# A fused attention and experts kernel: another order for the prologue and the first tile, and identity transposes on TensorE before the first expert product

**Profiler page.** How to read it: one execution, slowest core, us unless ns; L and a number is a source line. 1 busy time by engine, 2 the same in 40 slices (tenths; PEclk the granted TensorE clock), 3 DMA queues, 4 the chain that set the end, 5 groups by cost and what they waited for, 6 DMA issues and landing times.

```text
span 890.9 us, 15894 instructions
## 1 busy us (share of the span) xinstructions
PE 870.0 (98%) x4872; PEld 814.9 (91%) x4872; DVE 635.6 (71%) x1943; ACT 224.7 (25%) x566; POOL 127.8 (14%) x335
## 2 busy tenths in 40 slices
PE   6689999999999999999999999999999999999998
PEld 5689999999999999999999999999999999999996
DVE  6878868767586786767777577775768767576674
ACT  5522312213131221213112131221322212121131
POOL 5221111211011110111112011110111211011100
PEclk9699999999999999999999999999999999999999
DMA  9836514053141632425224351324415052141302
GB/s 313 300 121 169 152 58 137 28 162 122 56 126 39 170 103 62 120 63 174 84 63 121 107 172 40 94 77 130 151 51 144 28 154 76 37 97 40 94 25 95
DMA packets 68194, 96.96 MB, mean 109 GB/s; under 512 B 10905, under 2 KB 34105, under 8 KB 67874
## 3 DMA queue, kind: packets, MB, share of 16 engines
q1 hardware_dynamic: 59106, 86.79, 31.6%
q10 hardware_dynamic: 9024, 9.44, 4.7%
HBM read 77.07 MB, written 19.14 MB: 108 GB/s over the span
## 4 chain that ended last, share of the span: by engine, by line
issue 65%; PE 21%; POOLq 9%; POOL 3%; DVE 1%; DMA 0%; SPq 0%; ACT 0%; DVEq 0%; ACTq 0%
PE psQ L1336 12%; PE psM L1440 2%; POOLq L600 2%; POOLq L620 2%; PE psO L1440 2%; POOLq L623 2%; PE psQ L1440 1%; POOL limit L603 1%; POOLq L617 1%; POOLq L602 1%; POOLq L625 1%; PE psO L1282 1%; POOL pow_out L626 1%; POOL pow_tmp L616 1%; DMA MASK<-in_mask 0%
## 5 line engine op out<-in xcount | busy, mean ns | idle before, releaser
L1336 PE MATMUL psQ<-Wqkv_hi,hT_hi 128*128 128x384 f32 (+1 forms) x1024 | 351.4, 343 | 1.4 <-DVE hT_lo L896 1.4
L1336 PE MATMUL psQ<-Wqkv_lo,hT_hi 128*128 128x384 f32 (+1 forms) x1024 | 347.1, 339 | 0.0
L1336 PE MATMUL psQ<-Wqkv_hi,hT_lo 128*128 128x384 f32 (+1 forms) x1024 | 346.9, 339 | 0.0
L1033 DVE SCALAR_TENSOR_TENSOR acc<-psQ,RW,acc 128x192 f32<-128x192 f32 x448 | 164.6, 410 | 114.9 <-PE psQ L1336 112.2
L1336 PEld LDWEIGHTS psQ<-Wqkv_hi,hT_hi 128*128 128x128 f32 x1024 | 193.6, 189 | 7.6 <-DVE hT_lo L896 1.8
L1336 PEld LDWEIGHTS psQ<-Wqkv_lo,hT_hi 128*128 128x128 f32 x1024 | 193.6, 189 | 4.5
L1336 PEld LDWEIGHTS psQ<-Wqkv_hi,hT_lo 128*128 128x128 f32 x1024 | 193.2, 189 | 0.0
L615 POOL TENSOR_TENSOR pow_tmp<-b_mv,eps 128x1 f32<-128x1 f32 x32 | 8.3, 258 | 665.5 <-DVE b_mv L986 665.5
L852 ACT ACTIVATE mixedT_hi<-spread 128x512 fp32r<-128x512 f32 x64 | 40.5, 632 | 188.9 <-DVE spread L1207 144.5
L1440 PE MATMUL psO<-Wo_hi,mixedT_hi 128*128 128x512 f32 x120 | 51.6, 430 | 0.2 <-DVE mixedT_lo L1195 0.2
L1440 PE MATMUL psO<-Wo_hi,mixedT_lo 128*128 128x512 f32 x120 | 47.2, 393 | 0.0
(11 more groups left out here) (206 smaller groups left out, 1305.2 us busy)
## 6 DMA issues: line engine op xcount, KB each, us to landing
X<-in_x SPq DMA_DIRECT2D x32, 256.0 KB, 3.0
x_scratch<-X SPq DMA_DIRECT2D x32, 256.0 KB, 2.1
spread<-gates_scratch ACTq DMA_DIRECT2D x16, 512.0 KB, 6.4
resid<-x_scratch SPq DMA_DIRECT2D x32, 256.0 KB, 4.6
out<-resid SPq DMA_DIRECT2D x32, 256.0 KB, 2.4
merge_hi<-merge_scratch SPq DMA_DIRECT2D x28, 256.0 KB, 2.8
merge_lo<-merge_scratch SPq DMA_DIRECT2D x28, 256.0 KB, 3.2
spread<-gates_scratch SPq DMA_DIRECT2D x14, 512.0 KB, 6.5
```

The source lines that it names most:

```text
L1033: dve.scalar_tensor_tensor(out=acc[e][:], in0=src, scalar=w, in1=acc[e][:], op0=ALU.mult, op1=ALU.add).then_inc(expert_added, 1)
L1336: last = pe.matmul(psQ[g % 4][:, 0:first_col(g) + PW], a[:, c * P:(c + 1) * P], w[:, c, E + g * PW - first_col(g):E + (g + 1) * PW], start ...
```

**Starting point.**

- median of three runs: 891.56 us (890.25 to 892.92)
- the profiled execution's own time: 892.66 us
- its span in the trace: 890.9 us
- TensorE matmuls (PE): busy 870.0 us, 98% of the span
- VectorE (DVE): busy 635.6 us, 71%
- ScalarE (ACT): busy 224.7 us, 25%
- GpSimd (POOL): busy 127.8 us, 14%
- expert products (L1336): 3,072 matmuls, 343, 339 and 339 ns on average

**Task.**

```python
# step 1: cross-attention onto the context, turned, and merged along the sequence
scores = einsum('bqd,bkd->bqk', layernorm(x), ctx) / sqrt(512)
scores = where(mask, -1e9, scores)
atted  = swapaxes(softmax(scores) @ ctx, -1, -2)
x = x + einsum('bdl,ol->bdo', atted, W_merge) + b_merge
# step 2: experts, gated for each row
h  = layernorm(x)
rw = gating(h, sim_matrix, gates)          # 16 weights for each row
q  = einsum('bte,bted->btd', rw, einsum('btc,ecd->bted', h, q_proj))   # k, v alike
attn  = softmax(causal(q @ k.T / 8)) @ v
mixed = attn[:, :, None, :] * rw[..., None]
x = x + einsum('bted,edc->btc', mixed, o_proj)
```

**Change tried.**

- TensorE runs `keep_busy`, transposes of the identity into a PSUM bank that nobody reads, in groups of 16, 4 (five times), 3 (four times), 20 and 10, ahead of the first expert product.
- Prologue order: the score of tile n+1 is exponentiated ahead of the high half of tile n's merge matrix; the low half of G comes before the gate matrix and the moments of tile 4; the second context is turned after the first X2 sum and not before the last G sum; the low half of weight 0 is made whole, after `normalise(0)`; that of weight 1 comes after the turned rows.
- The power for the layer norm of rows 0 and 1 takes its padded variance from VectorE, so GpSimd has one operation ahead of it and not two and a drain. The low half of the bias moves from GpSimd to VectorE; the sum of squares of the gate matrix moves from TensorE (four matmuls, now one) to GpSimd.
- First tile: VectorE does a slot's gates and expert sums before its weight half; weights 4 to 7 are made in slots 0 to 3; `normalise(1)` comes in slot 3 and not 4, `low_rows(1)` in slot 4. The score of tile 5 leaves slot 4 for slot 6; its rows go to a buffer of their own and its later steps are spread to slots 7 and 9.

```diff
@@ -77,6 +77,7 @@
 WO_AT = {9 + 2 * n: n for n in range(8)}
 WO_LOAD_AT = {5: 0, 11: 1}
 RESID_SLOT = 25
+BUSY = {"ctx": 16, "score": 4, "G": 3, "stats": 20, "rows": 10}
 
 
 class Seq:
...
@@ -240,6 +241,7 @@
         bias_f, bias_lo, bias_hi = spare_wo[0:1, 3, :], merge[1][0:1, :], kT_lo[0:1, :]
         x_first = [X2[:], resid[0][:], resid[1][:], spare_wo[:, 6, :], spare_wo[:, 5, :]]
         xt_first = [XT[0][:], XT[1][:], probs[0][:], probs[1][:], spare_wo[:, 4, :]]
+        x_next, xt_next = spare_wo[:, 7, :], probs[0][:]
         merge_first = ([mixedT[n // 2][:, n % 2 * 2:n % 2 * 2 + 2, :].rearrange("p c l -> p (c l)") for n in range(4)],
                        [qkT[:, 0, :], qkT[:, 1, :]] + [v[:].rearrange("p t r d -> p (t r d)") for v in V])
         scratch = [spread[:, 2 * n:2 * n + 2, :].rearrange("p a l -> p (a l)") for n in range(2)]
...
@@ -523,10 +527,12 @@
                 keep_x2(0)
                 load_slice(0, 1)
                 load_x2(1)
-                load_xt(0, 1)
+                sp.wait_ge(x1_max_ready, TILES)
+                sp.dma_start(xt_next, turned(X1_LEAD)).then_inc(xt_in, 16)
+                sp.dma_start(x_next, row(x, X1_LEAD)).then_inc(x1_in, 16)
+                sp.dma_start(MASK[:, 1, :], row(mask, X1_LEAD)).then_inc(x1_in, 16)
                 for _ in range(10):
-                    n = moves.step()
-                load_x1(X1_LEAD, 1, n)
+                    moves.step()
                 for n in range(TILES):
                     sp.wait_ge(merge_lo, n + 1)
                     for part in range(2):
...
                     pool.tensor_tensor(x1_scale[p][:], x1_var[p][:], neg_half[:, 0:1], ALU.pow
                                        ).then_inc(x1_scale_ready, 1)
 
-                def powers(t, p):
+                def powers(t, p, padded=False):
 
 
                     pool.wait_ge(stats_ready, t + 1)
-                    pool.tensor_tensor(pow_tmp[:, 0:1], mv[:, 1:2], eps[:], ALU.add)
-                    pool.tensor_scalar(pow_tmp[:, 1:2], mv[:, 1:2], float(D), None, ALU.mult)
-                    pool.drain()
+                    if not padded:
+                        pool.tensor_tensor(pow_tmp[:, 0:1], mv[:, 1:2], eps[:], ALU.add)
+                        pool.tensor_scalar(pow_tmp[:, 1:2], mv[:, 1:2], float(D), None, ALU.mult)
+                        pool.drain()
                     pool.tensor_tensor(pow_out[p][:, 0:1], pow_tmp[:, 0:1], neg_half[:, 0:1], ALU.pow
                                        ).then_inc(pow_done, 1)
+                    if padded:
+                        pool.tensor_scalar(pow_tmp[:, 1:2], mv[:, 1:2], float(D), None, ALU.mult)
                     pool.drain()
                     for _ in range(2):
                         pool.tensor_tensor(pow_tmp[:, 1:2], pow_tmp[:, 1:2], pow_out[p][:, 0:1], ALU.mult)
...
                         pool.wait_ge(x1_max_ready, n - 1)
                     limits(n, n, n % 2)
                     x1_power(n, n % 2)
-                    if n == 0:
-                        pool.memset(causal_f, 0.0).then_inc(pool_init, 1)
-                        pool.wait_ge(pool_init, 6)
-                        pool.affine_select(out=causal_f, in_=causal_f, compare_op=ALU.is_ge, fill=CAUSAL_FILL,
-                                           base=0, pattern=[[-1, P]], channel_multiplier=1).then_inc(pool_init, 1)
+                    if n == 1:
+                        pool.wait_ge(ld_sim, 16)
+                        pool.tensor_tensor(sim_sq, sim_f, sim_f, ALU.mult)
+                        for width in (2, 1):
+                            pool.drain()
+                            last = pool.tensor_tensor(sim_sq[:, 0:width, :], sim_sq[:, 0:width, :],
+                                                      sim_sq[:, width:2 * width, :], ALU.add)
+                        last.then_inc(sim_squared, 1)
+                    if n == TILES - 1:
                         pool.iota(rev[:], pattern=[[-1, E]], base=E, channel_multiplier=0,
                                   allow_small_or_imprecise_dtypes=True).then_inc(pool_init, 1)
-                    if n == 1:
-                        pool.wait_ge(ld_sim, 16)
-                        pool.tensor_tensor(sim_sq, sim_f, sim_f, ALU.mult).then_inc(sim_squared, 1)
-                        pool.wait_ge(bias_made, 1)
-                        pool.tensor_tensor(bias_lo, bias_f, bias_hi.bitcast(F32), ALU.subtract).then_inc(bias_made, 1)
-                    if n == TILES - 1:
                         pool.wait_ge(sim_floored, 1)
                         pool.tensor_tensor(sim_rn, sim_ss, half_e, ALU.pow).then_inc(sim_rooted, 1)
                 pool.wait_ge(ld_x[TILES], 32)
                 pool.wait_ge(x1_max_ready, TILES - 1)
                 limits(TILES, TILES, 0)
                 x1_power(TILES, 0)
-                powers(0, 0)
+                powers(0, 0, padded=True)
+                pool.memset(causal_f, 0.0).then_inc(pool_init, 1)
+                pool.wait_ge(pool_init, 7)
+                pool.affine_select(out=causal_f, in_=causal_f, compare_op=ALU.is_ge, fill=CAUSAL_FILL,
+                                   base=0, pattern=[[-1, P]], channel_multiplier=1).then_inc(pool_init, 1)
 
                 def body(b, qkv, lead):
...
@@ -753,36 +768,36 @@
                 moves.step()
                 x1_exp(0, 0)
                 x1_high(0, 0, 0, 0)
-                merge_high(0)
                 moves.step()
                 x1_exp(1, 1)
+                merge_high(0)
                 x1_high(1, 1, 1, 0)
+                moves.step()
+                x1_exp(2, 0)
                 merge_high(1)
+                x1_high(2, 2, 0, 0)
+                moves.step()
+                x1_exp(3, 1)
+                merge_high(2)
+                x1_high(3, 3, 1, 0)
+                merge_high(3)
                 act.wait_ge(ld_gates, 16)
                 act.activation(gate_e, gate_e, ACT.Exp, scale=-1.0).then_inc(gate_e_made, 1)
-                moves.step()
-                x1_exp(2, 0)
-                merge_high(2)
-                x1_high(2, 2, 0, 0)
-                merge_high(3)
+                act.wait_ge(dve_init, 1)
+                slice_high(0)
                 act.wait_ge(ld_ctx[1], 16)
                 centre(ctx_first[1], centre_dump, 1)
-                moves.step()
-                x1_exp(3, 1)
-                x1_high(3, 3, 1, 0)
-                act.wait_ge(dve_init, 1)
-                copy_ctx(whole=ctx_f[1])
-                slice_high(0)
                 G_high(0)
                 w_high(0)
                 act.wait_ge(sim_normed, 1)
                 act.activation(simn[0], sim_f, ACT.Copy).then_inc(sim_hi, 1)
                 moves.step()
-                for g in range(1, 5):
+                w_high(1)
+                copy_ctx(whole=ctx_f[1])
+                w_high(2)
+                copy_rows(0)
+                for g in range(3, 7):
                     w_high(g)
-                copy_rows(0)
-                w_high(5)
-                w_high(6)
                 slice_high(1)
                 w_high(7)
 
...
@@ -979,11 +993,15 @@
                     dve.tensor_tensor(X2[:], psT[moves.bank()][:], X2[:], ALU.add).then_inc(moved_lo, 1)
                     return n
 
-                def row_stats(n):
+                def row_stats(n, padded=False):
                     dve.wait_ge(moved_lo, n)
                     dve.bn_stats(stats[:], X2[:])
                     dve.drain()
-                    dve.bn_aggr(mv[:], stats[:]).then_inc(stats_ready, 1)
+                    last = dve.bn_aggr(mv[:], stats[:])
+                    if padded:
+                        dve.drain()
+                        last = dve.tensor_scalar(pow_tmp[:, 0:1], mv[:, 1:2], LN_EPS, None, ALU.add)
+                    last.then_inc(stats_ready, 1)
 
                 def normalise(t, p):
                     dve.wait_ge(pow_done, t + 1)
...
                 dve.wait_ge(ld_x[2], 16)
                 x1_moments(2, 0, x_first[2])
                 x1_invert(0, 0)
+                x1_limit(1, 1)
                 x1_low(0, 0, 0)
-                x1_limit(1, 1)
-                dve.wait_ge(sim_summed, 1)
-                dve.tensor_scalar(sim_ss, psM[:, 0:E], NORM_FLOOR ** 2, None, ALU.max).then_inc(sim_floored, 1)
                 dve.wait_ge(ld_x[3], 16)
                 x1_moments(3, 1, x_first[3])
                 x1_invert(1, 1)
+                x1_limit(2, 0)
                 x1_low(1, 1, 1)
-                x1_limit(2, 0)
                 merge_low(0)
                 x1_invert(2, 0)
+                dve.wait_ge(att_lo, 2)
+                x1_limit(3, 1)
+                x1_low(2, 2, 0)
                 merge_low(1)
-                x1_low(2, 2, 0)
-                x1_limit(3, 1)
+                dve.wait_ge(sim_summed, 1)
+                dve.tensor_scalar(sim_ss, psM[:, 0:E], NORM_FLOOR ** 2, None, ALU.max).then_inc(sim_floored, 1)
+                x1_invert(3, 1)
```

(123 more changed lines are left out.)

2 lines of the change are left out of this document (added).

**Estimate beforehand.** The prediction took TensorE, busy for 98% of the span, to bound the kernel. Its terms, 3.0 + 2.2 + 3.5 - 2.8 = 5.9 us gained, gave 885.6 us, with a range of 883.2 to 888.8.

**After the run.** The edit hardly moved the run time (-0.27%).

The changed kernel takes 889.34 us (median of seven runs, 888.75 to 890.65) against 892.5 us for the kernel before, measured beside it (seven runs, 890.25 to 893.65). The ratio is 0.9973 with a 95% interval of 0.9961 to 0.9985: 2.4 us faster, 1.3 to 3.5 (the medians alone are 3.2 us apart). The profiled execution took 888.75 us, the fastest of the seven, with a span of 887.0 us; that of the kernel before took 892.66 us. So the two traces lie 3.9 us apart, more than the kernels.

What follows compares the result with a forecast made beforehand.

Steps and rivals of the forecast that it cites:

- The first product 3.0 us earlier: Ahead of the first expert product: shorter TensorE waits move its start from 31.76 us to near 28.7, about 3 us gained.
- 1.0 was counted: Prologue: VectorE starts on the low half of G behind less other work, about 1 us gained.
- 0.9 was counted, for the shorter GpSimd path: Prologue: the shorter GpSimd path gains about 0.9 us ahead of the first product.
- The 1.2 us for weight halves out of the way: Prologue: weight halves no longer stand ahead of the rows on VectorE, about 1.2 us gained.
- The first pair 2.2 us shorter by the clock: First pair of expert products: transposes hold the clock up through the waits, so some 2.2 of its 4.16 us come back.
- The 30 transposes, put at 8.2 us at the low clock: Ahead of the first product: transposes take 8.2 us at the low clock, about half at the high one, fitting the waits.
- The first tile's waits, 3.5 us back less 2.8 us of new ones: The wait at 53.99 and slow products behind it return about 3.5 us; late weight halves cost 2.8 us of new waits.
- the prediction's first: Ahead of the second tile: a microsecond taken from a TensorE wait there should reach the end.

**Why the prediction was wrong.**

The forecast was 885.6 us, 5.9 below the 891.56 us that were known of the kernel before, in a range of 883.2 to 888.8. Measured were 889.34 us beside 892.5 for the kernel before, a gain of 2.4 us with an interval of 1.3 to 3.5. The direction held, the size did not.

**The first product 3.0 us earlier: the sum came, its terms only in part.** It moved from 31.76 to 28.62 us. VectorE starts on the low half of G 1.3 us earlier (1.0 was counted), and from adding up the first rows (X) to normalising them it takes 2.56 us for 3.68, 1.1 less (0.9 was counted, for the shorter GpSimd path). The 1.2 us for weight halves out of the way were not there to gain: in the kernel before VectorE was idle for 0.89 and 1.02 us behind the two pieces in question, so they held nobody. In their place 0.7 us came from the X2 sum and the turning of the rows, whose matmuls ran at the high clock. So the fit of the sum is partly luck. It also hides that the first rows of x came later in the changed kernel's trace (in use at 6.32 us, and at 5.66 before): counted from there the prologue is 3.8 us shorter.

**The first pair 2.2 us shorter by the clock: it came in the main, and was worth nothing that these runs resolve.** The pair took 2.28 us for 4.16, 1.9 less; half of 4.16 is 2.1, not 2.2. The 30 transposes, put at 8.2 us at the low clock and half of that at the high one, took 3.6 at the high one. With the transposes taken out of the changed kernel the pair was slow again, and the kernel took 889.75 us, ratio 0.9979 (0.9967 to 0.9991) against 0.9973 (0.9961 to 0.9985). The transposes alone in the old order gave 1.0011 (0.9999 to 1.0024). Nobody needed these products earlier: VectorE reads the first of them, for the gates, only at 34 us, because it makes three weight halves (5.18 us) and the low half of the second context slice first.

**The first tile's waits, 3.5 us back less 2.8 us of new ones: near in size, for other reasons.** The wait of 2.65 us for the second tile's rows and the slow pair behind it (3.13 us, where such a pair takes 2.2 at the high clock) went. The new waits are 2.92 us, but only 0.63 of it is for a weight half; the rest is for sums over the experts and for the second and third tile's rows. What the sum did not have is the first tile's last pair at the low clock, 3.76 us. This is not what was missing at the end: with the clock held there by 14 more transposes that stretch was 1.9 us shorter, the wait for the third tile's rows 0.9 us longer, and the kernel took 891.58 us.

**The step that failed is the prediction's first: that a microsecond taken from a TensorE wait ahead of the second tile reaches the end.** TensorE was 98% busy and nearly all its waits lay ahead of the second tile, so the prediction added TensorE's times and took VectorE for a supplier that is late now and then. In the changed kernel VectorE is the chain. From about 28 us to the third tile's rows near 70 us it works through a fixed list (seven of the eight weight halves, gates, expert sums, statistics), and TensorE waits where it gets ahead. From the first gate sums (logits) to these rows the list takes 35.81 us in the changed kernel, 35.82 without the transposes, 35.85 with 14 more of them, 35.81 with the second context slice loaded early, however early the second tile had started. With four weight halves cut short, 4.8 us of the list, and TensorE's number of matmuls the same, it took 31.15 us, and the kernel 885.13 us, ratio 0.9925 (0.9908 to 0.9942). So the main cause of the size measured is VectorE's list: TensorE was 5.0 us ahead at the end of the first pair, but the list started only 0.9 us earlier and ran 2.2 us shorter, so that its end, the third tile's rows, came 3.1 us earlier in the traces.

**Where the lead went at first.** At the low half of the turned rows VectorE was 3.13 us earlier (27.88 for 31.01), and at its next fixed point, the low half of the second context slice, 0.93 us (34.02 for 34.95). A weight half of 1.7 us, which the prediction had booked as a gain since it no longer stood ahead of the rows, had only moved behind them: three halves stand there now (5.18 us) and two did before (3.42 us). Another 0.36 us was a wait for the load of that slice, 38.5 KB, issued at 25.5 us behind the weights and first used at 33.68. Without the transposes VectorE came sooner and waited 1.36 us there, so it gained nothing. With this load issued from ScalarE's queue at 22.2 us nobody waited for it. The Trainium skill says, in "DMA: Bandwidth & Descriptors", section "Queues, rings and completion order", that SyncE and ScalarE each have a row of rings of their own, one on each of the same 16 DMA engines, and that a DMA engine takes turns between the rows. The run agrees as far as it goes: ScalarE came to the slice at 33.27 us and it was there, but when it landed is not shown.

**What the measured gain is made of.** In the traces VectorE reaches the third tile's rows 3.1 us earlier: 0.93 by the start of its list, 2.17 by a list with less waiting in it, of which the new prologue alone, with the old first tile, showed 0.98 and the new order of the first tile the other 1.19. This is VectorE's side only. In the kernel before, and with the new prologue alone, TensorE came to these rows 0.7 and 0.6 us after they were ready, so there it was TensorE that was last, held before by VectorE at the second tile's rows. By the timed runs the new prologue alone is worth 0.3 us (ratio 0.9997, 0.9987 to 1.0007) and prologue and first tile together 1.9 (0.9979), so the order of the first tile carries most of it, though those two intervals just overlap.

**Where the clock does count.** A slow pair costs time where no wait for VectorE comes behind it. With the second slice loaded early VectorE had the third tile's rows at 69.63 us and not at 69.98, but the pair behind them took 3.88 us at the low clock, and the third tile started at 74.58 and not at 73.53. With 14 more transposes in the first tile the same happened at the same place. So the runs show that holding the clock ahead of the first product is worth nothing that can be resolved, and not that the clock never counts.

**What to carry to other kernels.**

Before you add up what a bound engine's early waits would give back, follow its supplier from there to the next point where the two meet again: if the supplier is itself busy through that stretch (here 33.3 of 36.0 us), the gain is what its list, with the waits in it, gets shorter or starts earlier. Filler work that holds a clock pays only where the matmuls behind it are what others wait for, and it stands in a queue in front of real work: sized for the high clock, it runs over when the clock is low. Work that is moved behind a waiting engine's input is still in the list.

**What the runs showed of the hardware.**

- The clock does not fall at a fixed length of wait. Behind a wait of 1.89 us, with the transposes taken out, the next pair ran at the high level; behind waits of 1.92 us, with 14 transposes more and with the second slice loaded early, it took 3.9 us at the low one. With the new prologue alone a wait of 3.09 us at 53.02 passed without loss, and one of 2.65 us in the kernel before did not. The rise of the clock varies as well: the 20 transposes of one and the same prologue took 2.35 us in one execution and 4.01 in another. The Trainium skill says, in "TensorE: Matmul & The Clock Gate", Part 1, that the number of slow matmuls at the start of one and the same kernel varies from run to run, and these two executions agree.
- In the kernel before, the time of an execution goes with its mean granted clock. Of 29 executions, the eight at 0.994 took 890.07 to 891.24 us and the thirteen at 0.989 or 0.990 took 892.34 to 894.39. Which pairs were slow in them is not shown.
- A granted clock of 1.00 in the first stretches of a trace is no proof. In the kernel before it stands at 1.00 for 5 to 20 us, yet 16 score matmuls took 3.67 us there, 0.23 us each, and 8 of the same shape 1.01 us at 43 us, 0.13 each. The transposes did not help the G sums either: in the changed kernel six of their twelve matmuls still start about 0.42 us apart (nine before), and they end at 20.5 us as against 20.4.
- The first rows of x were in use between 5.2 and 6.3 us in these traces, with the same loads ahead of them in each program's queue. The changed kernel's profile has the latest, 6.32, and the kernel without transposes, with 5.24, gained nothing at the third tile from it: VectorE's wait for the slice took it up.
